# Transformer block on eight cores: the integer weights on ScalarE's queue, two quads' maxima between row transfers

### Which function is being tuned?

```python
def L0_attn(x):                      # b = 8, t = 512, d = 128, 16 heads of 8
    c_kv = x @ W_DKV
    k = (c_kv @ W_UK).reshape(b, t, h, hd)
    v = (c_kv @ W_UV).reshape(b, t, h, hd)
    q = (x @ W_UQ).reshape(b, t, h, hd)
    scores = einsum('bqhd,bkhd->bhqk', q, k) * scale
    scores = where(causal, scores, -inf)
    ctx = einsum('bhqk,bkhd->bqhd', softmax(scores), v).reshape(b, t, d)
    return ctx @ W_O
...
x = layernorm(x + L0_attn(x))
x = layernorm(x + L0_ffn(x))         # gelu(x @ U1 @ V1 + b1) @ U2 @ V2 + b2
x = layernorm(x + L1_attn(x))        # h = h @ A.T + x_t @ B.T, y = h @ C.T; A, B, C spectrally normalised
x = layernorm(x + L1_ffn(x))         # silu(x @ wg.T) * (x @ wu.T) @ wd.T, weights int32 / 127
```

### What was edited?

The integer weights `wi` are no longer loaded by the Sync queue after the row transfers, but by ScalarE's queue, right after its own four row transfers. On the Sync queue the two maxima transfers of quad 1 come ahead of quad 3's rows and after the fourth of them, and those of quad 2 right after the rows, ahead of the five other weight loads.

```diff
             sp.wait_ge(s_mid, 2)
-            for n in (2, 3):
-                sp.wait_ge(s_preset[n], 2)
-                for half in range(2):
-                    for t in (0, 2, 5, 4, 1, 3):
-                        place(n, half, t)
-            sp.dma_start(wi[:, :, :], wi_in).then_inc(s_wi, 16)
+
+            def place_maxima(n, half):
+                sp.wait_ge(s_mr, misc_freed("max_t", n, half))
+                sp.dma_start(qk_all[HALF * half:HALF * half + 2, n, half, :, 1, :], max_rows[:, half, :]).then_inc(s_mdma[n][half], 16)
+
+            sp.wait_ge(s_preset[2], 2)
+            for half in range(2):
+                for t in (0, 2, 5, 4, 1, 3):
+                    place(2, half, t)
+            place_maxima(1, 0)
+            sp.wait_ge(s_preset[3], 2)
+            for t in (0, 2, 5, 4):
+                place(3, 0, t)
+            place_maxima(1, 1)
+            for t in (1, 3):
+                place(3, 0, t)
+            for t in (0, 2, 5, 4, 1, 3):
+                place(3, 1, t)
+            place_maxima(2, 0)
+            place_maxima(2, 1)
             sp.dma_start(wo[:, :], wo_in).then_inc(s_late, 16)
...
-
-            for n in range(QUADS):
-                if n not in DIRECT:
-                    for half in range(2):
-                        sp.wait_ge(s_mr, misc_freed("max_t", n, half))
-                        sp.dma_start(qk_all[HALF * half:HALF * half + 2, n, half, :, 1, :],
-                                     max_rows[:, half, :]).then_inc(s_mdma[n][half], 16)
...
+            def load_wi():
+                act.dma_start(wi[:, :, :], wi_in).then_inc(s_wi, 16)
+
...
-            copy_w1(); place(0); place(1); copy_m4(); copy_spectral(3); copy_spectral(4); copy_max(0, 0)
+            copy_w1(); place(0); place(1); load_wi(); copy_m4(); copy_spectral(3); copy_spectral(4); copy_max(0, 0)
```

### What did one profiled run look like?

The page is one execution under the profiler, slowest core; times in us unless marked ns, Lnnn a source line. Parts: engine busy times, 40 slices in busy tenths (PEclk is TensorE's granted clock), DMA queues, the critical chain, the costliest instruction groups (busy, mean ns, idle before and its releaser), DMA issues.

```text
span 110.3 us, 2276 instructions; the slowest of 8 cores (108.7 to 110.3 us)
## 1 busy us (share of the span) xinstructions
PE 91.7 (83%) x717; PEld 60.5 (55%) x717; DVE 72.4 (66%) x280; ACT 49.8 (45%) x118; POOL 47.5 (43%) x101
## 2 busy tenths in 40 slices
PE   4769799999949100999999899989998999999960
PEld 2137467664512000354443355778786898899950
DVE  4645709989968400379999687548445688886571
ACT  2306252298820100689939099463888510132300
POOL 6930299931998877008945300034031101033121
PEclk9999999999999975599999999999999999999999
DMA  2910152212222246000000000000000000000001
GB/s 30 230 49 0 24 120 71 61 31 51 53 52 50 48 114 199 6 3 1 1 0 6 0 3 0 6 0 0 0 0 0 6 0 0 0 0 6 24 27 48
DMA packets 3763, 3.63 MB, mean 33 GB/s; under 512 B 952, under 2 KB 3176, under 8 KB 3752
## 3 DMA queue, kind: packets, MB, share of 16 engines
q1 hardware_dynamic: 3176, 2.58, 9.0%
q10 hardware_dynamic: 448, 0.79, 3.0%
q0 software_dynamic: 128, 0.13, 0.6%
HBM read 1.64 MB, written 0.26 MB: 17 GB/s over the span
## 4 chain that ended last, share of the span: by engine, by line
PE 43%; SPq 26%; DVE 13%; DMA 7%; ACT 4%; issue 4%; POOL 1%; POOLq 1%
SPq L390 23%; DVE summed L706 7%; PE bank_s L1159 6%; DMA wq<-wq_in 4%; PE bank_s L949 4%; PE bank_ctx L967 4%; PE bank_s L1120 4%; PE bank_s L1169 3%; DMA qk_all<-max_rows 2%; PE bank_s L1076 2%; PE bank_s L850 2%; PE bank_misc L1159 2%; PE bank_misc L1105 2%; ACT parts L538 2%; PE bank_misc L1179 1%
## 5 line engine op out<-in xcount | busy, mean ns | idle before, releaser
L706 DVE CUSTOM_DVE_ANT_0 summed<-bank_s,fence 128x384 bf16<-128x384 f32 (+2 forms) x64 | 27.4, 485 | 13.6 <-PE bank_s L929 13.5
L603 ACT ACTIVATE probs<-bank_s 128x512 f32<-128x512 f32 x40 | 21.1, 603 | 14.4 <-PE bank_s L949 14.2
L522 POOL TENSOR_TENSOR rstd<-mv,minus_half 128x1 f32<-128x1 f32 x16 | 8.7, 550 | 37.7 <-DVE mv L785 37.4
L949 PE MATMUL bank_s<-qk_all 128*128 128x384 bf16 (+2 forms) x64 | 14.1, 317 | 5.8 <-DMA qk_all<-max_rows 5.7
L967 PE MATMUL bank_ctx<-probs,v_aug 128*9 128x512 f32 (+3 forms) x128 | 10.7, 437 | 3.6 <-POOL probs L513 3.6
L929 PE MATMUL bank_s<-qk_all 128*128 128x384 bf16 (+2 forms) x64 | 13.4, 308 | 0.1
L949 PEld LDWEIGHTS bank_s<-qk_all 128*128 128x128 bf16 x64 | 5.6, 103 | 12.2 <-issue 9.0
L513 POOL TENSOR_SCALAR_AFFINE_SELECT probs<-probs 128x512 f32<-128x512 f32 x12 | 7.4, 632 | 8.4 <-ACT probs L603 8.4
L788 DVE TENSOR_SCALAR xn<-bank_s,mv,rstd 128x128 f32<-128x128 f32 x16 | 6.5, 408 | 3.8 <-POOL rstd L522 3.6
L929 PEld LDWEIGHTS bank_s<-qk_all 128*128 128x128 bf16 x64 | 5.3, 100 | 5.7 <-DVE row_max L706 2.2
L1159 PE MATMUL bank_s<-h_sb,pw 128*128 128x128 f32 x42 | 7.9, 298 | 0.0
(11 more groups left out here) (176 smaller groups left out, 188.0 us busy)
## 6 DMA issues: line engine op xcount, KB each, us to landing
qk_all<-parts SPq DMA_DIRECT2D x40, 32.0 KB
wi<-wi_in SPq DMA_DIRECT2D x1, 576.0 KB, 4.4
wabc<-wabc_in ACTq DMA_DIRECT2D x1, 384.0 KB, 5.3
xT<-xT_in ACTq DMA_DIRECT2D x1, 256.0 KB, 3.6
out<-xn SPq DMA_DIRECT2D x4, 64.0 KB, 1.6
qk_all<-parts ACTq DMA_DIRECT2D x4, 32.0 KB
qk_all<-parts POOLq DMA_DIRECT2D x4, 32.0 KB, 2.3
w<-w_in SPq DMA_DIRECT2D x1, 80.0 KB, 5.0
```

The lines of the kernel that those rows point to most:

```text
L522: nc.gpsimd.tensor_tensor(rstd[:, stage, i:i + 1], mv[:, stage, i, 1:2], minus_half[:, :], ALU.pow)._wait_ge(s_aggr[stage], i + 1).then_in ...
L603: nc.scalar.activation(dst, src, ACT.Exp, scale=SCALE)._wait_ge(s_s2, k + 1).then_inc(s_exp, 1)
L706: last = v.tensor_tensor_reduce(out=parts_of_tile(summed, k, tile)[b][3], in0=scores, in1=fence[:, SEQ - cols:SEQ], scale=1.0, scalar=MASK ...
L949: last = mm(dst, keys_of(n, h)[:, j * P:(j + 1) * P], queries_of(n, h)[:, j * P:SEQ], start=True, stop=not in_psum)
```

### How long did it take before?

| | before |
|---|---|
| median of 3 runs | 111.55 us (111.06 to 111.99) |
| the profiled execution's own time | 112.0 us |
| its span, the slowest of 8 cores | 110.3 us (108.7 to 110.3) |
| granted TensorE clock, mean of a core | 0.949 to 0.969 |
| busy: PE, DVE, ACT, POOL | 91.7, 72.4, 49.8, 47.5 us |
| share of the chain that ended last: PE, Sync queue, DVE | 43%, 26%, 13% |
| `wi<-wi_in` (576 KB) | issued at 38.66, 4.4 us to landing |

### What was predicted before the run?

The Sync queue's order was taken as the bound, holding back quad 1's maxima and TensorE's second pass. 111.55 - 6.7 (5.7 earlier start + 1.0 clock) + 0.2 (quad 2's maxima, early weights) = 105.0 us, range 103.6 to 107.2.

### Did it help?

Run time went down by 3.9%.

The changed kernel took 107.62 us (median of 4 runs, 106.30 to 108.53) against 111.63 us before. The ratio is 0.961, with a 95% interval of 0.951 to 0.971. Times here are medians over all runs of a kernel, and a ratio leaves out its slow runs, such as the one at 108.53 us. The profiled execution took 107.55 us, and its cores' spans are 103.1 to 105.9 us. The forecast was 105.0 us with a range up to 107.2: the direction is right, but about 2.6 us of the gain are missing.

The account below looks back on a forecast made before the run.

Parts of the forecast that it names:

- The bound: Sync queue order delays quad 1's first maxima to 41.57, so TensorE's second pass over quad 1 starts only at 44.05.
- The mask does not move: GpSimd mask before PV block 3 stays at 37.93, so the second pass starts near 38.35, not 44.05: 5.7 us gained.
- I take 1.0 us: 3.45 us after the second pass's start, granted clock 0.58: full clock saves 1.0 of a possible 1.45 us.
- I take 0.2 us back: Quad 2's maxima, tight as copy and queue are free near 42.2, and the early weight load: 0.2 us lost.
- The sum on the slowest core: Whole kernel: 5.7 us from the earlier second pass plus 1.0 from the clock, less 0.2: 111.55 to 105.0 us.
- The slower side: Early 576 KB weights delay quads 1 and 2's rows by 4.4 us, new low clock costs 3.4: 112.7 us; slower 0.03.

### Why the prediction fell short

**The bound, and the main cause of the result: right.** The prediction said that the Sync queue's order held back TensorE's second pass over quad 1 (the transposed scores, which need the row maxima that this queue transfers), and that the maxima's new place would bring it forward. It started at 43.15 us (mean of the cores) before and at 38.09 after, 5.1 us earlier, and the mean span of a core fell by 5.1 us too, from 109.7 to 104.5. This is the main cause of the gain. With the maxima moved and the weights left on the Sync queue it started at 38.10; with the weights moved alone, at 41.71. The early weights were no risk but a condition: left behind quad 3's rows they held GpSimd's dequantisation and quad 1's masks for 2.3 to 4.0 us, and that kernel took 110.11 us against 107.62.

**"The mask does not move", so the second pass starts at 38.35: this step failed.** The next bound was named rightly: TensorE waits for a GpSimd mask ahead of the product of probabilities and values, and the second pass over quad 1 starts behind that. But its time was read from one core of the kernel before, where nothing depended on it. The chain to it runs through VectorE's first negation of row maxima, TensorE's transposes and spectral products, and GpSimd's roots and scales. On four of eight cores that negation fell into a GpSimd memset and took 1.4 to 1.6 us instead of 0.17, and the mask came 1.0 us later. On the slowest core the second pass started at 39.69 us, 1.3 us later than forecast. One core before the change had the same collision and lost nothing by it, as the queue was later still. With all negations written as a reduction, none took over 0.16 us. By "SBUF — State Buffer" of the Trainium skill, section "Who interferes with whom", a VectorE tensor_scalar in a two-port mode and a GpSimd instruction exclude each other on a shared port pair, while a tensor_reduce never contends. The traces agree: beside the same three masks the old form took 1.91 us and the reduction 0.16.

**"I take 1.0 us" for the clock: the term was mis-sized, and what there was of it was lost.** The clock did stay full on six of eight cores, and their stretch after the start took 2.06 us, not the 3.45 of the kernel before. With nothing in the way, the rest of the kernel from the second pass's start on then takes 65.7 to 65.8 us at full clock instead of the mean of 66.5 before: 0.75 us. That was measured with only the first negation changed, and again with quad 2's first maxima earlier. Cores of these two kernels with the low clock in that stretch took 66.1 to 66.4 us, so the clock's own part was 0.3 to 0.7 us; and with all negations as reductions the two kinds of core differed by 0.2 us at most. Most of a shorter stretch is lost again further on. In the changed kernel as it is, the rest takes 66.53 to 66.58 us on those six cores, a gain of nothing. The reason is the next term.

**"I take 0.2 us back" for quad 2's maxima and the weights: mis-sized.** The prediction saw that quad 2's maxima were tight, but counted every row transfer at 0.64 us. On the six cores TensorE waited 0.8 to 1.3 us for these maxima, as one of the row transfers ahead of them took 1.4 to 1.9 us. Behind this wait VectorE's first negation of quad 3 fell next to three GpSimd masks, where it took 1.5 to 2.0 us instead of 0.25. In both kernels that had neither, with only the first negation changed or with quad 2's first maxima earlier, the rest was 0.8 us shorter at full clock. How much of that is the wait and how much the negation stays open, as both went together.

**The sum on the slowest core, and the metric.** From the slowest core before to the slowest after, the second pass started 4.4 us earlier instead of 5.7, and what follows it took 0.1 us less instead of the 0.8 forecast: 4.5 us of 6.5. The metric takes the slowest of eight cores. While the queue held all cores back, their second passes started within 1.7 us; afterwards they spread over 3.0 us (36.65 to 39.69), as differences from the start-up and the collision came through. Mean span: minus 5.1 us; slowest span: minus 4.4; time: minus 4.0. The last difference is that the profiled execution of the kernel before, at 112.0 us, lay 0.4 above its median. What the first collision costs in the time itself, four runs do not settle: with all negations as reductions the time was 106.73 us, and its interval overlaps the changed kernel's. With only the first negation changed the collision was gone too, and yet the time was 107.55 us: in the profiled execution three cores, the slowest among them, lost nearly 2 us to a low clock before their first score tile.

**The slower side**, that the early weights would delay the rows of quads 1 and 2, did not occur. With the weights moved alone the second pass started earlier on every core, and the kernel was 1.0 us faster. One issue less is 0.5 us, and the maxima landed in 1.8 us instead of 1.8 to 2.5, which is 0.4 us in the mean.

### What carries over to other kernels?

A bound read off a trace for "after" is only as firm as the chain behind it: while something later hides it, collisions on that chain cost nothing, so look at it on every core, not only on the slowest. In a queue that issues in order, place a transfer by when its user needs it, and check the next transfer of the same kind as well. A stretch that gets shorter is not a kernel that gets shorter: here 1.2 to 1.6 us less in one stretch came out as 0 to 0.7 us at the end. A short VectorE tensor_scalar on SBUF beside GpSimd work can last as long as that work; as a one-source reduction it took at most 0.16 us on every core.

### What did the hardware show that was not expected?

- VectorE's negation of 128x8 elements took 0.17 us alone and up to 1.98 us beside GpSimd. Beside the memset its start decides it: where it started 0.09 us or more ahead of the memset's recorded start it was free; where it started 0.06 ahead of it, or during it, it lasted to the memset's end. Written as a reduction it took 0.16 us even in the middle of three masks. "SBUF — State Buffer" of the Trainium skill, section "Who interferes with whom", says "Issue order, not op shape, decides who blocks"; the first half agrees with these rows, while here a change of the instruction also removed the wait, as the section's own line on tensor_reduce has it.
- TensorE's granted clock fell on some cores and not on others of one execution with the same program. After about 2 us without work ahead of the second pass, it fell to the lower of its two levels (1.2 GHz; 0.51 over 39 to 42 us on core 1) on two of eight cores in the changed kernel and on five of eight with quad 2's first maxima earlier. It also fell at 13.3 to 14.4 us, while TensorE was busy without a pause: with all negations as reductions six warm-up matmuls took 2.8 us instead of 1.5 on one such core, and it lost about 2 us. This early fall hit two cores there, three with only the first negation changed, two with the weights left on Sync, and none in the other five profiled executions.
- At least one of a core's forty row transfers took 1.0 to 2.1 us to issue instead of 0.60, in four kernels on every core; in the other four kernels none took over 0.83, though some of these differ in one VectorE instruction or in the order of three transfers. What decides it was not tested.
